# VectorE's wait for the scattered edge records, moved from the sixth to the thirteenth step of the second hop

## What was changed

VectorE's loop over the steps of the second hop waits for the reloaded records, and computes the row numbers from them, at the end of the step with i = 12 instead of i = 5.

```diff
                     if 1 <= i <= TILES:
                         hop2_product(i - 1, (i - 1) % 2)
-                    if i == 5:
+                    if i == 12:
                         dve.wait_ge(s_srt, 16)
                         index_relations(ALL_CHUNKS)
```

## The computation

```python
# hop: 3125 nodes of 256 values, 53,125 edges in order of dst, self loops among them
h = x
for _ in range(2):
    msg = segment_sum(norm[:, None] * h[src], dst, num_segments=N)
    h = 0.5 * msg + 0.5 * x
h = relu(h)
x_new = h @ W.T + b
...
# rel, twice: one of 8 relation matrices for each edge
xt = einsum('ni,rio->rno', x, W)
msg = relu(xt[edge_type, src] + b)
h = segment_sum(msg, dst, num_segments=N)
```

## Baseline

| what | value |
|---|---|
| time, median of 3 (lowest to highest) | 2763.16 us (2759.89 to 2766.13) |
| the profiled execution: its time, its span | 2765.97 us, 2764.1 us |
| busy share of the span: TensorE, VectorE, ScalarE, GpSimd | 89%, 46%, 22%, 47% |
| granted TensorE clock, mean (full is 1) | 0.947 |
| the chain of waits that ended last: GpSimd, TensorE, issue, VectorE | 36%, 36%, 14%, 10% |
| GpSimd, 416 scattering DMAs | 402.7 us busy, 968 ns each |
| GpSimd, idle before gathers into `t_sb`, until a store of relation rows landed | 206.0 us in all |

### Its profile

The page is one execution under the profiler, slowest core; times in us unless marked ns, Lnnn a source line. Parts: engine busy times, 40 slices in busy tenths (PEclk is TensorE's granted clock), DMA queues, the critical chain, the costliest instruction groups (busy, mean ns, idle before and its releaser), DMA issues.

```text
span 2764.1 us, 33928 instructions
## 1 busy us (share of the span) xinstructions
PE 2453.4 (89%) x12568; PEld 1887.7 (68%) x12569; DVE 1259.9 (46%) x2740; ACT 596.9 (22%) x1767; POOL 1296.8 (47%) x1500
## 2 busy tenths in 40 slices
PE   6799999999979999999979999999799877787666
PEld 4588888888855658888757777777556555554444
DVE  7778788788658661111223333233334322332221
ACT  0355565555510130000012111011111100110000
POOL 2000000000032777777740027777677677777776
PEclk9899999999989999999989999999999988998888
DMA  3022222222235654555434455554566544454443
GB/s 92 19 108 90 91 89 102 96 90 91 108 115 194 222 168 136 154 157 156 140 115 144 145 164 180 166 157 144 169 169 171 154 133 134 140 155 121 118 116 100
DMA packets 137117, 367.34 MB, mean 133 GB/s; under 512 B 39008, under 2 KB 51406, under 8 KB 136938
## 3 DMA queue, kind: packets, MB, share of 16 engines
q1 hardware_dynamic: 49828, 194.94, 20.4%
q0 software_dynamic: 54544, 114.01, 15.9%
q10 hardware_dynamic: 32566, 56.07, 5.5%
HBM read 246.10 MB, written 118.80 MB: 132 GB/s over the span
## 4 chain that ended last, share of the span: by engine, by line
POOL 36%; PE 36%; issue 14%; DVE 10%; DMA 2%; ACT 2%; DVEq 0%; POOLq 0%; SPq 0%; ACTq 0%
POOL gathered L878 16%; POOL edges_parted L855 15%; PE agg L1177 7%; PE agg L1055 6%; POOL t_sb L878 5%; PE y L1291 4%; PE y L1026 4%; PE y L985 3%; PE agg L1256 3%; PE prod L978 2%; DVE gathered L1681 2%; PE y L1256 2%; ACT gathered L1402 1%; PE y L1029 1%; PE agg L935 1%
## 5 line engine op out<-in xcount | busy, mean ns | idle before, releaser
L878 POOL DMA_INDIRECT gathered<-table_rel,idx_rel x612 | 596.3, 974 | 210.9 <-issue 183.1
L1256 PE MATMUL agg<-gathered,stream 128*128 128x256 f32 x1582 | 432.2, 429 | 177.4 <-DMA gathered<-table_rel,idx_rel 174.7
L1256 PEld LDWEIGHTS agg<-gathered,stream 128*128 128x128 f32 x1582 | 328.4, 214 | 274.7 <-issue 208.1
L855 POOL DMA_INDIRECT edges_parted<-edges,gathered x416 | 402.7, 968 | 137.8 <-issue 136.9
L1177 PE MATMUL agg<-t_sb,stream 128*128 128x256 f32 (+1 forms) x1875 | 378.7, 363 | 10.3 <-DMA stream<-counts_dense 10.0
L1177 PE MATMUL agg<-gathered,stream 128*128 128x256 f32 (+1 forms) x1875 | 382.1, 363 | 1.4 <-DVEq L2068 1.4
L878 POOL DMA_INDIRECT t_sb<-table_rel,idx_rel x244 | 238.1, 976 | 280.0 <-DMA table_rel<-y_sb 206.0
L1177 PEld LDWEIGHTS agg<-t_sb,stream 128*128 128x128 f32 (+1 forms) x1875 | 300.2, 160 | 85.1 <-issue 12.2
L1177 PEld LDWEIGHTS agg<-gathered,stream 128*128 128x128 f32 (+1 forms) x1875 | 300.8, 160 | 74.8 <-DVEq L2068 1.8
L1055 PE MATMUL agg<-h_sb,stream 128*128 128x257 f32 x1250 | 336.1, 393 | 0.0
L794 POOL IOTA gathered<- 128x416 f32 x1 | 0.5, 483 | 670.7 <-PE agg L1044 670.7
(11 more groups left out here) (251 smaller groups left out, 2664.0 us busy)
## 6 DMA issues: line engine op xcount, KB each, us to landing
table_rel<-y_sb ACTq DMA_DIRECT2D x200, 256.0 KB, 3.3
stream<-weights_dense SPq DMA_DIRECT2D x50, 832.0 KB
stream<-counts_dense SPq DMA_DIRECT2D x50, 800.0 KB, 4.5
stream<-weights_dense SPq DMA_DIRECT2D x50, 768.0 KB, 4.4
weights_dense<-stream SPq DMA_DIRECT2D x25, 832.0 KB, 3.4
weights_dense<-stream SPq DMA_DIRECT2D x25, 768.0 KB, 3.2
counts_dense<-t_sb SPq DMA_DIRECT2D x25, 416.0 KB, 4.0
gathered<-table_rel,idx_rel POOLq DMA_INDIRECT x612, 2.8
```

What stands on the lines that cost most here:

```text
L855: pool.indirect_dma_start(parted_dram, bass.IndirectOffsetOnAxis(ap=spot[:, c:c + 1], axis=0), edges[:, c, :], None).then_inc(s_sorted, 16)
L878: pool.indirect_dma_start(rows_at(u, k), None, tables[RELS[which // 2]][0:REL * P * (TILES if which % 2 else SPLIT)], bass.IndirectOffsetO ...
L1256: mm = pe.matmul(to, hot[:, c - first, :], rows_at(u, c % QUAD), start=c == lo, stop=c == hi - 1)
```

## Measured

The kernel now needs 0.65% less time.

| | before | after |
|---|---|---|
| time, median (lowest to highest) | 2764.55 us (2759.89 to 2766.13) | 2747.07 us (2746.78 to 2748.55) |
| span of the profiled execution | 2764.1 us | 2746.7 us |
| busy share of the span: TensorE, VectorE, ScalarE, GpSimd | 89%, 46%, 22%, 47% | 89%, 46%, 22%, 47% |
| granted TensorE clock, mean | 0.947 | 0.953 |
| the chain that ended last: GpSimd, TensorE, issue, VectorE | 36%, 36%, 14%, 10% | 23%, 54%, 9%, 10% |

The ratio of the times, after to before, is 0.9935 with a 95% interval of 0.9922 to 0.9948. The median is 17.5 us lower.

The account below looks back on a forecast made before the run. The prediction took TensorE to set the second hop's pace, and the store releasing the gathers to carry the whole gain: 2763.2 less 17.9 us (15.0 idle, 2.9 clock) gives 2745.3 us, range 2740 to 2750 us.

Parts of the forecast that it names:

- 15.0 us of idle TensorE: Second hop, step 6: TensorE finds no free bank while VectorE waits at the end of step 5, and idles 15.0 us.
- 2.9 us of lower clock: Second hop, after the idle time: TensorE runs at granted clock 0.85 for 19 us, losing about 2.9 us.
- the 2763.16 us that the sum starts from: Whole kernel before the change: the starting time, written 2763.2 us in the prediction, from which 17.9 us is taken.
- the row: Profile row for the second hop's wait, cited for TensorE idling 15.0 us without a free bank.
- The slack on the other side: GpSimd's row numbers come at 1540 us, but its gathers need relation rows landing at about 1615: 75 us of slack.
- that store: Last store of the relation rows of 14 tiles; it releases the gathers, so the whole gain should reach the end.
- The feared throttling of an unbroken TensorE: Second hop, nine steps at clock 0.88: cost 24 us, time about 2769 us; slower by over 0.2% had chance 0.02.

## Review

### Why the prediction was right

- **The cause of the saving.** The prediction said that VectorE, waiting at step 5 of the second hop for records that landed 25.4 us later, left TensorE without a free bank for 15.0 us. This is the main cause, and it is shown: with the wait alone put back at step 5, and the computation left at step 12, TensorE idled 14.7 us and the kernel took 2765.20 us, as before (2765.11). With the wait left at step 5, but 32 of the 416 scattering DMAs left out so that the records were there before VectorE came, and with the places that stayed unfilled naming different table rows, VectorE did not wait and the kernel took 2747.51 us, close to the change (2747.07). It is the waiting, not the place in VectorE's order. One end is open: the change with the same treatment of its unfilled places took 2743.11 us, 4.4 us less. Up to the store that releases the gathers the two take the same (255.1 and 255.0 us), so these 4.4 us do not arise where the wait stands; what they are, no run settles.
- **The size.** The prediction counted 15.0 us of idle TensorE and 2.9 us of lower clock, 17.9 together. From the hop's first relational product to the store that releases the gathers, the time fell from 272.7 to 255.1 us, by 17.7 unrounded. The median fell by 17.5 us. It came out at 2747.07 us, 1.8 us above the forecast 2745.3; 1.4 of them are the kernel before, which took 2764.55 us beside the change and not the 2763.16 us that the sum starts from.
- **The clock's share.** In the 19 us in which TensorE started again the granted clock was 0.85; after the change it is 1.00. The prediction's 2.9 us for this count a little twice: TensorE stood idle for the first 0.93 us of that stretch, at a clock of 0.50, so about 0.5 us of them are already in the 15.0. Without it the sum is 17.4 us; the 17.7 measured leave 2.7 us beside the idle time. With the wait moved to step 4 TensorE idled 34.5 us and the stretch was 36.8 us longer than with the change (291.9 less 255.1), so 2.3 us are left for the clock; the same 19 us show 0.88 there, which by the prediction's way of counting is 0.12 x 19 = 2.3, and 2.1 without the 0.41 us in which TensorE was still idle. The Trainium skill, page "TensorE: Matmul & The Clock Gate", section "HAM oscillation — how this bites in real kernels", describes this: an idle gap drops the clock to the half rate, and the burst behind it pays the throttled time times one less the clock ratio. The trace agrees, with 0.50 in the idle 28 us of the kernel with the wait at step 4.
- **Why 15.0 and not 25.4.** TensorE had work of its own left when VectorE stopped; call its length the lead. The prediction took the 15.0 us from the row and didn't work out the lead, which the runs give. VectorE was away for its wait and 0.9 us of computing: 25.4 + 0.9 less 15.0 leaves 11.3 us; with the wait at step 4, 44.8 + 0.9 less 34.5 leaves 11.2; with the wait alone at step 5, 25.9 less 14.7 leaves 11.2. At step 6 VectorE was away for 6.4 + 0.9 = 7.3 us, less than the lead: TensorE lost nothing, and the kernel took 2746.29 us. So step 6 would have been enough. The count also corrects one detail: the prediction put all 15.0 us down to the wait, but by this count 0.9 of them was the computation that stood behind it. In the time, that 0.9 us could not be seen.
- **The slack on the other side.** The prediction said that the row numbers would come at about 1540 us, 75 us ahead of the store's landing. They were ready at 1539.8 us (1538.9 + 0.9), and the store landed at 1614.7 us (1612.36 + 2.34): 74.9 us.
- **Nothing given back.** The prediction held that all that follows hangs on that store. From the store's start to the end of the span it was 1133.7 us before and 1134.3 us after; with the store up to 36 us later (wait at step 4) it was 1135.3 us. The feared throttling of an unbroken TensorE did not come: after the change it was busy for all 255 us from 1357 to 1612 us, at a granted clock of 1.00.

### What to carry to other kernels

VectorE's wait stopped all that stood behind it in VectorE's order, also the evictions, which had no use for the records. Its price was the time that VectorE was away, less the lead of TensorE, which it feeds: 26.3 us of absence less 11.3 us of lead, and 2 to 3 us of clock on top. So look for a place behind the producer's end by the trace, or within the lead ahead of it, and still ahead of the consumer's need: here steps 6 and 12 were both late enough (those between were not run), and with step 12 the consumer still had 75 us.

A long producer in the chain of waits need not be a bottleneck. Before the change the chain ran over GpSimd's scattering (15% of the span), only because VectorE's wait tied TensorE to its last microseconds; after it the same scatter is off the chain, with its 402 us of work unchanged. The Trainium skill, page "Perfetto Trace Analysis", section "Optimization Strategy", advises finding the gaps of the engine that matters and the semaphore behind each; the trace agrees here, where the 15.0 us gap of TensorE led by way of VectorE to the reload.

### What the runs showed that was not expected

Gathering one table row over and over was dear here. With 32 of the scattering DMAs left out, 4096 more places of the edge list held padding, all of it naming row 0 of the table, in each of the two relational layers, and the kernel took 2779.16 us; with the same number of gathers, packets and bytes but the rows spread, 2747.51 us. Four transfers on the chain, three gathers and a store of relation rows, took 10.5 to 13.5 us, where the median gather lands in 2.8 us and the median store of relation rows in 3.4 us. Together they are some 35 us above these medians, an estimate that comes near the 31.7 us between the two times.

The changed kernel may pay for this too: its gathers cover 428 chunks, 12 more than the 416 that are scattered, so 12 x 128 = 1536 places hold padding on one row. With that padding spread the kernel took 2743.11 us, 4.0 us less than the changed kernel, and the part behind the store went from 1134.3 to 1131.2 us. The two ratios to the kernel before overlap in their intervals (0.9903 to 0.9936 and 0.9922 to 0.9948), so this smaller gain is likely but not settled. Why one row is slow, no run here shows.
